# Six tiles of a causal convolution computed with channels on the partitions, in a fused state-space, expert and attention kernel

**Trace summary.** The page is one execution under the profiler, slowest core; times in us unless marked ns, Lnnn a source line. Parts: engine busy times, 40 slices in busy tenths (PEclk is TensorE's granted clock), DMA queues, the critical chain, the costliest instruction groups (busy, mean ns, idle before and its releaser), DMA issues. The chain is left out here.

```text
span 124.5 us, 2400 instructions; the slowest of 8 cores (120.4 to 124.5 us)
## 1 busy us (share of the span) xinstructions
PE 111.3 (89%) x918; PEld 102.5 (82%) x918; DVE 74.9 (60%) x225; ACT 53.2 (43%) x122; POOL 34.8 (28%) x60
## 2 busy tenths in 40 slices
PE   0069899998999999999998889999999999799992
PEld 0059799996999998998875779889899998799991
DVE  0149289769392927525577748796455835465972
ACT  0441769642458932227144429670261001159500
POOL 6353034794920040003811500120303121101100
PEclk9999999999999999999999999999997569999999
DMA  2788991000000000000000000000000000000001
GB/s 56 106 243 211 315 311 51 0 0 0 3 5 0 0 0 5 0 0 0 5 0 3 0 5 0 0 0 3 5 0 0 0 0 0 0 5 0 0 0 42
DMA packets 2221, 4.28 MB, mean 34 GB/s; under 512 B 521, under 2 KB 1185, under 8 KB 2082
## 3 DMA queue, kind: packets, MB, share of 16 engines
q1 hardware_dynamic: 1616, 3.77, 11.1%
q10 hardware_dynamic: 594, 0.36, 1.2%
HBM read 4.00 MB, written 0.13 MB: 33 GB/s over the span
## 5 line engine op out<-in xcount | busy, mean ns | idle before, releaser
L1190 PE MATMUL stateEven<-WxT 128*128 128x256 f32 x88 | 14.8, 330 | 0.0
L1190 PEld LDWEIGHTS stateEven<-WxT 128*128 128x128 f32 x88 | 13.5, 233 | 0.1
L1112 PE MATMUL convA<-WxT,hT 128*128 128x256 f32 x84 | 12.5, 292 | 0.0
L345 POOL TENSOR_TENSOR lr<-lv,minus_half 128x1 f32<-128x1 f32 (+1 forms) x10 | 7.5, 750 | 16.5 <-DVE lv L921 10.7
L1112 PEld LDWEIGHTS convA<-WxT,hT 128*128 128x128 f32 x84 | 10.9, 189 | 0.2
L443 POOL TENSOR_SCALAR xc<-xc 128x512 f32<-128x512 f32 x4 | 2.6, 661 | 20.0 <-ACT xc L643 20.0
L714 DVE BATCH_NORM_STATS2 bst<-x 128x6 f32<-128x128 f32 x16 | 3.5, 280 | 7.3 <-DMA x<-in_x 7.3
L569 ACT ACTIVATE xc<-xc 128x512 f32<-128x512 f32 x7 | 4.2, 624 | 5.6 <-DVE xc L766 5.6
L994 DVE SCALAR_TENSOR_TENSOR xc<-xc,xs 128x512 f32<-128x512 f32 (+1 forms) x10 | 5.7, 585 | 1.2 <-DVE xs L982 0.5
L854 DVE TENSOR_TENSOR xs<-xc,dec 128x512 f32<-128x512 f32 x6 | 4.0, 686 | 3.9 <-ACT xc L569 3.9
L1198 PE MATMUL small<-headmean,cols 128*8 128x4 f32 x4 | 0.2, 166 | 6.0 <-DMA cols<-in_cols 6.0
(11 more groups left out here) (315 smaller groups left out, 295.5 us busy)
## 6 DMA issues: line engine op xcount, KB each, us to landing
x<-in_x SPq DMA_DIRECT2D x4, 256.0 KB, 8.0
gu_raw<-in_gu SPq DMA_DIRECT2D x1, 1024.0 KB, 13.2
wzbc<-in_wzbc SPq DMA_DIRECT2D x1, 640.0 KB, 10.5
wdn<-in_dn SPq DMA_DIRECT2D x1, 512.0 KB
attw<-in_att SPq DMA_DIRECT2D x1, 256.0 KB
wx<-in_wx ACTq DMA_DIRECT2D x1, 128.0 KB, 8.0
conv_bias<-in_bias ACTq DMA_DIRECT2D x1, 128.0 KB, 9.9
WoT<-in_wo SPq DMA_DIRECT2D x1, 128.0 KB
```

The costliest lines, as they stand in the source:

```text
L345: pool.tensor_tensor(dst, src, minus_half[:, 0:n], ALU.pow).then_inc(done[1], 1)
L1112: ins = pe.matmul(dst, left(a), right(b), start=start and n == 0, stop=stop and n == 2, skip_group_check=shared_bank)
L1190: pe.matmul(pZ[0][:, 0:rows.shape[1]], weights, rows, start=True, stop=True)
```

**Starting point.**

- median of three timed runs: 125.85 us
- the profiled execution, its own time: 126.3 us
- its span on the slowest core: 124.5 us (the eight: 120.4 to 124.5)
- TensorE matmul busy: 111.3 us (89%), 918 matmuls
- VectorE, ScalarE, GpSimd busy: 74.9, 53.2, 34.8 us
- granted TensorE clock: full, but for two slices near 90 to 100 us (0.7 and 0.5)
- last state sums of the first layer: gather of the last tile from 61.63 us
- end of the first layer's last product: 69.76 us (69.05 and 0.71)

**Reference program.**

```python
# first layer, on layer-normed x of shape (4, 512, 128); D_INNER 256, 8 heads, state 64, chunks of 64
proj = rms(h, g_in) @ W_in.T                 # z | x | B | C | dt
x  = silu(causal_conv(proj_x, conv_w, 4 taps per channel) + conv_b)
dt = softplus(mean over a head (dt_raw @ W_dt.T + b_dt));  logA = dt * A
lcs = cumsum(logA) in a chunk;  M = tril(exp(lcs_l - lcs_s));  G = C @ B.T
intra = (G * M) @ x
states = sum over tokens of exp(decay to the chunk's end) * B * x   # carried over the chunks
inter = exp(lcs) * (C @ state)
y = ((intra + inter) + x * D) * silu(z);  out = x_in + rms(y, g_out) @ W_out.T
# then: expert layer (8 experts, top 2), attention layer, expert layer again
```

**Change tried.** Tiles 8, 9, 10 and 12, 13, 14 are convolved in another layout. Four "units", each of three tiles by 128 channels, are projected once, with the channels on the partitions (three matmuls of 3 x 132 columns). ScalarE applies the first tap and the bias while it reads the bank, VectorE adds three taps with a scalar per partition, ScalarE applies SiLU. TensorE transposes each unit back, and VectorE multiplies by the decay while it reads the transposed bank. Tiles 11 and 15 form a pair of the old kind. The own tiles are convolved, with a bias matmul, into the bank of the even state sums before those sums start. The skip term `x * D` becomes a diagonal added to M. All four sums are scaled after one last gather. The low parts of several weights and the triangle masks move from VectorE to GpSimd.

```diff
-PAIRS = [(4, 5), (6, 7), (0, 1), (8, 9), (2, 3), (12, 13), (10, 11), (14, 15)]
+PAIRS = [(4, 5), (6, 7), (0, 1), (11, 15)]
+STRIDE = [1, 1, 1, 4]
+UNITS = [(k, g) for g in (2, 3) for k in range(2)]
+UB = 3
...
+            def unit(n):
...
+                product(unit_bank(n), lambda a: WxU[:, a, k * P:(k + 1) * P],
+                        lambda a: hT[:, a, 0:UB, at:at + TAPS + P]).then_inc(u_psum, 1)
+
+            def turned_unit(n):
+                k, g = UNITS[n]
+                pe.wait_ge(acc_ready, g - 1)
...
+                for b in range(UB):
+                    ins = turned(turned_bank[n][:, b * P:(b + 1) * P], acc(g)[:, k, b, :])
+                ins.then_inc(r_psum, 1)
...
+            def first_tap(n):
...
+                act.activation(acc(g)[:, k, :, :], unit_bank(n)[:, :, 1:1 + P], ACT.Identity, bias=cols[:, bias_at:bias_at + 1],
+                               scale=cols[:, at:at + 1]).then_inc(u_first, 1)
...
+            def unit_taps(n):
...
+                    ins = dve.scalar_tensor_tensor(acc(g)[:, k, :, :], unit_bank(n)[:, :, 1 + tap:1 + tap + P], cols[:, at:at + 1],
+                                                   acc(g)[:, k, :, :], ALU.mult, ALU.add)
...
+            def weighted_unit(n):
...
+                dve.wait_ge(r_psum, n + 1)
+                dve.tensor_tensor(by_head(xs[:, 4 * g:4 * g + UB, k * P:(k + 1) * P]),
+                                  by_head(turned_bank[n][:, 0:UB * P].rearrange("p (b c) -> p b c", b=UB)),
+                                  tiles.unsqueeze(3).to_broadcast([P, UB, H // KI, HD]), ALU.mult).then_inc(r_done, 1)
...
# TensorE's order
-            conv(4)
-            gather(0)
-            gather(1)
-            conv(5)
-            gather(2)
-
+            unit(3)
+            project(wC, 1, bc_ready)
+            pe.wait_ge(heads_own, 1)
+            pe.wait_ge(taps_beside, 2)
+            for t in range(NOWN):
+                ins = conv_tile(OWN_T + t, own_bank[t], biased=True)
+            ins.then_inc(x_psum, 1)
+            pe.wait_ge(u_done, 2)
+            conv(3, 0, biased=True)
...
+            gather(PAIRS[2])
+            conv(3, 1, biased=True)
+            pe.wait_ge(u_done, 3)
+            turned_unit(0)
+            turned_unit(1)
+            pe.wait_ge(r_done, 2)
+            gather(range(8, 8 + UB))
...
+            turned_unit(2)
+            turned_unit(3)
+            pe.wait_ge(xs_ready, 4)
+            pe.wait_ge(r_done, 4)
+            gather((*range(12, 12 + UB), *PAIRS[3]), last=True)
...
             state(0)
-            conv_tile(LAST, 0)
-            gather(6)
-            pe.wait_ge(xb_ready, LAST)
-            conv_tile(LAST, 1)
             own_sums(0)
-            gather(7)
+            state(1)
             inter(0)
-            state(1)
             own_sums(1)
```

More of the change, by code:

```diff
@@ L173, in hybrid_layer @@
         sz = sb("sz", [P, NOWN, DI])
-        xD = sb("xD", [P, NOWN, DI])
+        t1 = sb("t1", [P, NOWN, DI])
+        WxU = sb("WxU", [P, 2, DI], F32R)
+        hO = sb("hO", [P, 2, TAPS, TOK], F32R)
+        eye = sb("eye", [P, CH])
         e2 = sb("e2", [P, NOWN, DI])
@@ L220, in hybrid_layer, with acc, unit_bank @@
         hP = wgu[:, :, :, :].rearrange("p a (t e) f -> p a t (e f)", t=TAPS)
-        base, base2, yi = (x[:, 4 * g:4 * g + 4, :].rearrange("p (t k) c -> p t (k c)", t=NOWN) for g in (1, 2, 3))
+        wx, wxT = y[:, 0, :].rearrange("p (k c) -> p k c", k=KI), y[:, 1, :]
+        bias = Zs[0:1, :, :, :].rearrange("p k b c -> p (k b c)")[:, 0:NBIAS]
+        sel_r = hT[0:2 * E, HI, :, :].rearrange("p b l -> p (b l)")[:, 0:E * P].rearrange("p (e l) -> p e l", e=E)
+        yi = xs[:, OWN_T:OWN_T + NOWN, :]
+        eyeD = Sb[:, :, :, :, :].rearrange("p k b g d -> p (k b g d)").rearrange("p (g t k l) -> p g t k l", g=2, t=NOWN, k=NPAIR)
+        def acc(g):
+            return xc[:, 4 * g:4 * g + UB, :].rearrange("p b c -> p (b c)").rearrange("p (k b l) -> p k b l", k=KI, b=UB)
+        def unit_bank(n):
+            return pX[n % 3][:, 0:UB * (TAPS + P)].rearrange("p (b l) -> p b l", b=UB)
         wC = A2[:, :, :, :, :, :].rearrange("p a g t k l -> p a (g t k l)")[:, :, 0:H * DS]
@@ L266, in tokens @@
         def tokens(a, i, tap):
+            if i < OWN_T:
+                return hP[:, a, tap, i * P:(i + 1) * P]
             if i < 4:
-                return hP[:, a, tap, i * P:(i + 1) * P]
+                return hO[:, a, tap, (i - OWN_T) * P:(i - OWN_T + 1) * P]
             j, b = divmod(i - 4, NB)
@@ L278, in half_tiles, with own_tiles, pair @@
             return hP[:, :, tap, :].rearrange("p a (r l) -> p a r l", l=CH)
-        def conv_bank(n):
-            return pX[n % 3]
-        last_bank = [pX[1], pX[0]]
+        def own_tiles(tap):
+            return hO[:, :, tap, :].rearrange("p a (r l) -> p a r l", l=CH)
+        def pair(tile, n):
+            a, z = PAIRS[n]
+            return tile[:, a:z + 1:STRIDE[n], :]
+        conv_bank = [pX[0], pX[1], pX[2], pX[1]]
+        own_bank = [pZ[0][:, t * DI:(t + 1) * DI] for t in range(NOWN)]
+        gz_bank = pX[0]
+        turned_bank = [pX[2], pX[0], pX[1], pX[2]]
         intra_bank = [pT[1], pX[1]]
@@ L380, in _ @@
             for tile, op, pattern, mult in ((after, ALU.is_gt, [[-1, P]], 1), (upto_half, ALU.is_ge, [[1, P]], -1)):
-                pool.affine_select(out=tile[:, :], in_=ones[:, :], compare_op=op, fill=0.0, base=0,
-                                   pattern=pattern, channel_multiplier=mult)
+                ins = pool.affine_select(out=tile[:, :], in_=ones[:, :], compare_op=op, fill=0.0, base=0,
+                                         pattern=pattern, channel_multiplier=mult)
+            link(ins)
+            for half in range(2):
+                r = slice(half * CH, (half + 1) * CH)
+                pool.tensor_copy(eye[r, :], ident[r, r])
+                pool.tensor_copy(after_half[r, r], after[r, r])
+                pool.memset(after_half[r, (1 - half) * CH:(2 - half) * CH], 0.0)
+                link(pool.tensor_copy(tri[r, :], upto_half[r, r]))
             pool.affine_select(out=earlier[:, :, :], in_=ones[:, 0:E * E].rearrange("p (i j) -> p i j", i=E),
@@ L406, in _ @@
             ins.then_inc(res_ready, 1)
+            pool.wait_ge(wBC_hi, 1)
+            pool.tensor_tensor(wB[:, LO, :], wzbc[:, WB:WB + H * DS], wB[:, HI, :].bitcast(F32),
+                               ALU.subtract).then_inc(wBC_made, 1)
+            pool.wait_ge(res_ready, 1)
+            pool.wait_ge(h_ready, 5)
+            pool.tensor_copy(hO[:, :, PAD, :], hP[:, :, PAD, TOK:].bitcast(F32))
             pool.wait_ge(hT_ready, NG - 1)
@@ L410, in _, with masked @@
             for tap in range(PAD):
-                ins = pool.tensor_copy(half_tiles(tap)[:, :, NB:, 0:PAD - tap],
+                ins = pool.tensor_copy(own_tiles(tap)[:, :, :, 0:PAD - tap],
                                        hT[:, :, :, BEFORE + tap:BEFORE + PAD].bitcast(F32))
             ins.then_inc(heads_own, 1)
-            for g in range(2):
+            def masked(g):
                 pool.wait_ge(M_exp, g + 1)
@@ L419, in _ @@
                                    ALU.mult).then_inc(M_ready, 1)
[L420 to L423, removed]
+            masked(0)
+            pool.wait_ge(wBC_hi, 2)
+            pool.tensor_tensor(wC[:, LO, :], wzbc[:, WC:WC + H * DS], wC[:, HI, :].bitcast(F32),
+                               ALU.subtract).then_inc(wBC_made, 1)
+            masked(1)
+            pool.wait_ge(row_in, 16)
+            for g in range(2):
+                ins = pool.tensor_tensor(eyeD[:, g], eye[:, :].unsqueeze(1).unsqueeze(1).to_broadcast([P, NOWN, NPAIR, CH]),
+                                         row("dskip").rearrange("p (k two) -> p k two", two=2)[:, :, g].unsqueeze(
+                                             1).unsqueeze(3).to_broadcast([P, NOWN, NPAIR, CH]), ALU.mult)
+            link(ins)
+            for g in range(2):
+                pool.wait_ge(weighed, g + 1)
+                pool.tensor_tensor(M[:, g, :, :].rearrange("p a l -> p (a l)"), M[:, g, :, :].rearrange("p a l -> p (a l)"),
+                                   eyeD[:, g].rearrange("p t k l -> p (t k l)"), ALU.add).then_inc(W_ready, 1)
+            pool.wait_ge(W_ready, 2)
+            pool.memset(Sb[:, :, :, :, :], 0.0).then_inc(sb_zero, 1)
             pool.wait_ge(sz_ready, 1)
@@ L467, in _ @@
             act.dma_start(wx[:, :, :], wx_d).then_inc(wx_in, 16)
[L468 to L470 removed]
+            act.dma_start(win_dt[:, :], wdt_d).then_inc(wx_in, 16)
+            act.dma_start(wxT[:, :], wxt_d).then_inc(side_in, 16)
+            act.dma_start(bias[:, :], bias_d.unsqueeze(0)).then_inc(side_in, 16)
+            act.dma_start(conv_bias[:, :], bias_d[0:DI].partition_broadcast(P)).then_inc(side_in, 16)
             def copy(dst, src, done, scale=1.0):
@@ L521, in _, with beside @@
             copy(hown[:, :], pT[0][:, TOK:], hown_ready, col("gin"))
[L523 to L531, removed]
```

(169 more changed lines are left out.)

186 lines of the change are left out of this document (81 added, 105 removed).

**Estimate beforehand.** The prediction took TensorE, full between about 20 and 63 us, as the bound: 4.8 us saved less 1.5 us of waits gives 3.3 us, so 122.5 us, with a range of 120.3 to 125.2.

**Effect.** New time over old: 1.0523, so slower.

The changed kernel takes 132.5 us in the median (131.76 to 133.74, four runs) beside 125.67 us (125.36 to 126.14, four runs) before. The ratio is 1.0523, with a 95% interval of 1.043 to 1.0616: slower by 5%, where 122.5 us was forecast. Ratios here compare undisturbed executions only, while the medians also hold those in which a die, or some cores, ran at a lower clock and the time was some per cent longer; where the two differ, go by the ratio.

What follows compares the result with a forecast made beforehand.

Steps and rivals of the forecast that it cites:

- stays mostly hidden: First-layer stretch: VectorE's twelve multiply-adds, some 6.5 us, mostly fit its idle time, over half of the stretch.
- The way to the slower side: GpSimd's added work slows VectorE, decays come late, TensorE waits 5 us or more: about 127.5 us; slower by over 1%: 0.09.
- The first term, TensorE's work: Matmul time, about 20 to 63 us: 9.1 us given back, less 2.7, 1.8 and 0.8; TensorE keeps about 4, perhaps 5.
- The waits: Late prefix: transposed units wait for decay scaling, and scaling all four sums precedes the first state product; 1.5 us lost.

**Why the prediction was wrong.**

The main cause of the 5% is that the decay rates came late, because they ran beside GpSimd. The rates are a few operations of 32 to 96 elements per partition on VectorE, and every weighting of a tile, and so every gather, waits for them. In the changed kernel they followed three tap operations (1.92 us), and that put them beside a string of 512-wide operations of GpSimd, in which they took 1.21, 1.13 and 0.92 us instead of 0.26, 0.18 and 0.19. TensorE stood idle for 1.07 and 1.69 us, and its clock fell to 0.50 behind that. Moving the first unit's taps behind the rates, and nothing else, brought the kernel from 1.0523 to 1.0052 of the kernel before (interval 0.9979 to 1.0126; the medians are 132.5 and 128.24 us), and the stage from the first convolution to the last gather from 46.8 to 42.1 us. Holding GpSimd back until the rates were made, with the taps still ahead of them, brought the same stage to 42.3 us.

Point by point:

- **The step that failed: VectorE's added work "stays mostly hidden".** The forecast counted VectorE's added work (6.5 us forecast; twelve taps at 0.64 us are 7.7) against VectorE's idle time over the whole stretch. What counted was one short chain in VectorE's program, the rates, and what GpSimd did at the time they ran. With the taps in front they fell into the 5.8 us in which GpSimd is busy without a gap, and took 4.1 us in all instead of 1.1. For the stage up to the last gather it was enough to take either away, the taps in front or GpSimd's work beside; with GpSimd held back the taps in front cost 0.2 us. A sum of busy time couldn't show that.
- **The way to the slower side was named and mis-sized.** GpSimd slowing VectorE, late decays and a waiting TensorE were written down with 127.5 us, inside a 9% chance. That mechanism was the right one. Its size was put at 5 us or more of waiting; TensorE waited 2.8 us for the rates, and the fall of the clock behind it and the waits at the layer's end, told below, came on top. With GpSimd held back until the rates were made, the same operations took 0.26, 0.18 and 0.19 us, with the taps still ahead of them. The page "SBUF — State Buffer" of the Trainium skill, section "Who interferes with whom", says that a VectorE instruction with two inputs in SBUF contends with a GpSimd instruction that reads SBUF, and that the loser waits the instruction out rather than sharing. The trace agrees: `logA` took 1.21 us beside GpSimd operations of 1.3 us and 0.26 us without them.
- **The clock was left out.** No term was set for it, as the kernel before has 1.00 on all eight cores between 38 and 46 us. The changed kernel has 0.79 on all eight. Matmuls without use in the idle time kept it at 1.00 and shortened the stage by 1.5 us with the decays as late as ever. In the Trainium skill, "TensorE: Matmul & The Clock Gate", Part 1, two states of the clock are named, 1.2 GHz behind idleness and 2.4 GHz behind busy time. The trace agrees: the granted clock was 0.50 behind TensorE's idle time, and 1.00 on all eight cores where that time was filled.
- **The first term, TensorE's work, had the right parts and too high a sum.** The parts were 9.1 us given back, less 2.7, 1.8 and 0.8, which leaves 3.8 us; the sum went on with 4.8. TensorE's busy time in the first layer fell from 50.9 to 47.1 us on cores whose clock stayed full, so by 3.9 us. A unit's three matmuls took 0.63 us, as estimated (0.22 each).
- **The waits were put at 1.5 us; even with the decays repaired they took back nearly the whole gain.** With only the taps moved behind the rates, and on a core whose clock stayed full, TensorE stood idle in the first layer for 5.4 us (52.5 less 47.1), in the kernel before for 1.8 (52.7 less 50.9): 3.6 us more, for 3.9 us of work saved. The new idle pieces are 0.86 and 0.95 us for the transposed units, 0.67 us for the scaling of all four sums (0.23 before), 0.60 us ahead of the second tile's inter product, and about 1.0 us for ScalarE's `M`, while 0.43 us at a hand-over just ahead of it have gone. From the last gather to the layer's last product it was 10.5 us for 7.0. The first state product (1.05 us) and the first own sums (1.05 us), which used to run between convolutions, stand behind the last gather in the changed kernel, where nothing overlaps them. With the decays repaired and the own sums and the first inter product put forward again, the idle time was 4.6 us, and the ratio was 0.9914 (0.9863 to 0.9964).

So the change can gain about 1%, with two moves in its order, and not the 2.7% forecast. The order at the layer's end alone, with the decays late, gave 1.0458 (1.0385 to 1.0531), not to be told from the changed kernel.

Open: how much of the 132.5 us is due to later falls of the clock. Between 70 and 82 us the changed kernel's profile shows 0.86 on six of eight cores, that of the kernel before 0.92 on one. Between 92 and 110 us the changed kernel has 0.81 or 0.91 on all eight, the kernel before on three cores only (0.91, 0.91 and 0.81). On the profile's page of the kernel before that fall covers three slices from 93 to 103 us (0.7, 0.5 and 0.6), and not two. No run isolated these stretches.

**What to carry to other kernels.**

When work moves to an engine that looks half idle, look in that engine's program for the short operations that now stand behind it, and ask who waits for them and what the neighbouring engines do when they now run: here 1.9 us of taps pushed about 1 us of rates into GpSimd's busy stretch, and it became 4 us. Work pulled out of a full stretch and placed behind its last instruction isn't free though the busy time stays the same. After such a change read the granted clock behind each new hole: here the lower clock added 1.5 us to 2.8 us of waits.

**What the hardware showed that I had not expected.**

- VectorE's operations on 32 elements per partition went from 0.18 to 1.13 us beside GpSimd's 512-wide ones. An operation with a scalar on 16 elements (`ls`) took 0.88 us for 0.17 in the same way. Taps that read PSUM and SBUF were not slowed: placed behind the rates, three of them took 1.92 us beside GpSimd's 512-wide operations, and with GpSimd held back 1.93.
- The clock fell on all eight cores behind idle pieces of 0.98, 1.07 and 1.69 us, with matmul work between them; from 36 to 38 us TensorE was busy for 0.43 of 2.00 us. On the slowest core it was back at 1.00 in the window from 44 us.
